# One-hot chunks for two tables at a time, and group products in two column tiles of 64

## The diff under test

One-hot chunks are made for a pair of tables in one instruction of 125 x 512, and each is announced and freed by itself; before, places in the ring were freed, and chunks announced, by whole tables. The ring holds 8 of the pair chunks, all of them made ahead, in place of 22 single chunks. A pair of tables now fills two PSUM banks, one for each table, and its products alternate between them. In `gram` one matmul covers two samples: 64 weight columns and 2 x 26 moving columns, of which the two diagonal blocks of 32 x 26 are used, and the copies out of PSUM take 32 partitions each, so that there are twice as many. `embT` has 32 rows for a sample in place of 27. The second half of `layer2` and the last part of `layer1` are put into the middle of the group products. The first loads of ids are cut in another way, and the load of ids for the second half (`load_cast(1, 1)`) is issued ahead of those of the top layers' weights.

```diff
-CHUNKS = [HOT_CH] * NH + [BIG_CH] * NB
 LOOKED = (8, 10, 10, 10, 10, 10, 10, 10)
-RING = 22
-EARLY = 3
+RING = 8
+EARLY = 2
...
+def pair_chunks(j):
+
+    return HOT_CH if 2 * j < NH else BIG_CH
+
+
+def chunks_before(k, j=0):
+    return sum(pair_chunks(i) for h in range(k) for i in range(LOOKED[h] // 2)) + sum(pair_chunks(i) for i in range(j))
...
-        embT = sb("embT", [D, 2, JT * SPG * SLOTS + 6])
-        onehot = sb("onehot", [128, RING, HALF], f32r)
+        embT = sb("embT", [D, 2, JT * SPG * ROWS + 2])
+        onehot = sb("onehot", [128, RING, 2, HALF], f32r)
...
+        HOT_PS = hot_ps + dots_ps
...
-        def dots_part(t, b, side):
+        def dots_part(t, b, s):
 
             at = t * JT + GPB * b
-            return dots[64 * side:64 * side + 64, :, at:at + GPB]
-
-        def dots_bank(tile, b, side):
-            v = DOTS_PS[tile][b % 4][64 * side:64 * side + 64, 0:GPB * 32].rearrange("p (g c) -> p c g", g=GPB)
-            return v[:, 0:COLS, :]
+            return dots[32 * s:32 * s + 32, :, at:at + GPB]
+
+        def dots_bank(tile, b, s):
+
+            v = DOTS_PS[tile][b % 4][32 * s:32 * s + 32, :].rearrange("p (g c) -> p c g", g=GPB)
+            return v[:, s % 2 * 32:s % 2 * 32 + COLS, :]
...
-            def hot(k, i):
-
-                j = i // 2
-                if i % 2 == 0 and j >= 2:
-                    pe.wait_ge(hot_in, 1 + copies_before(k) + j - 1)
-                if k and i in (0, 2):
-                    pe.wait_ge(dots_v, 2 * GB * k - 3 + j)
-                    pe.wait_ge(dots_a, 2 * GB * k - 3 + j)
-                if k == 0 or (k == 1 and i >= NH):
-                    pe.wait_ge(split_lo, NEEDS[i] + 1)
-                pe.wait_ge(onehot_ready, tables_before(k) + i + 1)
-                out = hot_ps[j % 2][:, (i % 2) * HALF:(i % 2 + 1) * HALF]
-                high, low = (hot_hi[:, i, :], hot_lo[:, i, :]) if i < NH else (big_hi[:, i - NH, :], big_lo[:, i - NH, :])
-                look_up(out, high, low, chunks_before(k, i), CHUNKS[i]).then_inc(hot_done, 1)
-
-            def look_up(out, high, low, at, count):
+            def hot(k, j):
+
+                if j >= 2:
+                    pe.wait_ge(hot_in, 2 + copies_before(k) + j - 1)
+                elif k:
+                    pe.wait_ge(dots_v, 2 * GB * k - 2 + 2 * j)
+                    pe.wait_ge(dots_a, 2 * GB * k - 2 + 2 * j)
+                if k == 0 or (k == 1 and j == NH // 2):
+                    pe.wait_ge(split_lo, NEEDS[j] + 1)
+                banks = HOT_PS[2 * (j % 2):2 * (j % 2) + 2]
+                small = 2 * j < NH
+                at, count = chunks_before(k, j), pair_chunks(j)
                 for c in range(count):
-                    for side, part in enumerate((high, low)):
-                        mm = nc.tensor.matmul(out, part[:, c * D:(c + 1) * D], onehot[0:HOT_K, (at + c) % RING, :],
-                                              start=(c == 0 and side == 0), stop=(c == count - 1 and side == 1))
-                return mm
+                    pe.wait_ge(onehot_ready, at + c + 1)
+                    for u, ps in enumerate(banks):
+                        for side in range(2):
+                            table = ((hot_hi, hot_lo) if small else (big_hi, big_lo))[side][:, 2 * j + u - (0 if small else NH), :]
+                            mm = nc.tensor.matmul(ps[:, 0:HALF], table[:, c * D:(c + 1) * D],
+                                                  onehot[0:HOT_K, (at + c) % RING, u, :],
+                                                  start=(c == 0 and side == 0), stop=(c == count - 1 and side == 1))
+                    mm.then_inc(hot_done, 1)
...
-            def gram(k, t):
+            def gram(k, t, between=None):
 
                 done = turned_before(GR * (t + 1))
                 if t == 1:
                     pe.wait_ge(turned_v, TURNS.count("v") * k + done[0])
                 pe.wait_ge(turned_a, TURNS.count("a") * k + done[1])
                 pe.wait_ge(dense_in, k + 1)
-                pe.wait_ge(hot_in, 1 + copies_before(k + 1))
+                pe.wait_ge(hot_in, 2 + copies_before(k + 1))
                 for b in range(GB):
+                    if b == GB // 2 and between:
+                        between()
                     u = t * GB + b
                     if u >= 4 or k:
                         pe.wait_ge(dots_v, 2 * GB * k + max(u - 3, GB if k == NHALF - 1 and t == 1 else 0))
                         pe.wait_ge(dots_a, 2 * GB * k + max(u - 3, GB if k == NHALF - 1 and t == 1 else 0))
                     for m in range(GPB):
-                        for s in range(SPG):
-                            one = ((GPB * b + m) * SPG + s) * SLOTS
-                            mm = nc.tensor.matmul(DOTS_PS[2 * k + t][b % 4][32 * s:32 * s + 32, m * 32:m * 32 + COLS],
-                                                  embT[:, t, one + 1:one + 1 + ROWS], embT[:, t, one:one + COLS],
-                                                  start=True, stop=True, tile_position=(0, 32 * s))
+                        for side in range(2):
+                            one = ((GPB * b + m) * SPG + 2 * side) * ROWS
+                            two = embT[:, t, one:one + 2 * ROWS].rearrange("d (s r) -> d s r", s=2)
+                            out = DOTS_PS[2 * k + t][b % 4][64 * side:64 * side + 64, m * 64:(m + 1) * 64]
+                            mm = nc.tensor.matmul(out.rearrange("p (s c) -> p s c", s=2)[:, :, 0:COLS],
+                                                  embT[:, t, one + 1:one + 1 + 2 * ROWS], two[:, :, 0:COLS],
+                                                  start=True, stop=True, tile_position=(0, 64 * side))
                     mm.then_inc(dots_full, 1)
...
-                layer2(p, 1, before, M1)
...
-                for n in range(LOOKED[k]):
-                    hot(k, n)
+                for j in range(LOOKED[k] // 2):
+                    hot(k, j)
                 if p < 0:
                     turn(k, 0, 0, GR)
                 else:
                     turn_and_layer2(k, 0, p, 1)
-                gram(k, 0)
+                gram(k, 0, None if p < 0 else lambda: layer2(p, 1, 1, M1))
                 if p >= 0:
                     layer3(p)
                 parts = [] if last else [(0, 2), (2, 4), (4, GR)]
                 for m in range(M1):
                     if m < len(parts):
                         turn(k, 1, *parts[m])
-                    layer1(q, m)
+                    if last or m < M1 - 1:
+                        layer1(q, m)
...
-                gram(k, 1)
+                gram(k, 1, None if last else lambda: layer1(q, M1 - 1))
...
             def hot_out(k, j):
-                act.wait_ge(hot_done, tables_before(k) + 2 * j + 2)
-                row = 1 + (NG + 2 * j if 2 * j < NH else NG - NB)
-                for t in range(2):
-                    v = hot_ps[j % 2][:, :].rearrange("d (f t j s) -> d t j s f", f=2, t=2, j=JT)
-                    out = copy(rows(t, row, 2), v[:, t])
+                act.wait_ge(hot_done, chunks_before(k, j + 1))
+                for u in range(2):
+                    row = 1 + (NG + 2 * j if 2 * j < NH else NG - NB) + u
+                    v = embT[:, :, 0:JT * SPG * ROWS].rearrange("d t (x r) -> d t x r", r=ROWS)
+                    out = copy(v[:, :, :, row], HOT_PS[2 * (j % 2) + u][:, 0:HALF].rearrange("d (t x) -> d t x", t=2))
                 out.then_inc(hot_in, 1)
 
             def turn_out(k, t, first, last):
@@ -735,7 +742,9 @@
                     if b in between:
                         between[b]()
                     act.wait_ge(dots_full, 2 * GB * k + t * GB + b + 1)
-                    copy(dots_part(t, b, 1), dots_bank(2 * k + t, b, 1)).then_inc(dots_a, 1)
+                    for s in (2, 3):
+                        out = copy(dots_part(t, b, s), dots_bank(2 * k + t, b, s))
+                    out.then_inc(dots_a, 1)
...
-                    i = table_of(chunk) - tables_before(k)
-                    c = chunk - chunks_before(k, i)
-                    old = chunk - RING
-                    if old == 0 or (old > 0 and table_of(old) != table_of(old - 1)):
-                        dve.wait_ge(hot_done, table_of(old) + 1)
-                    row = c if i < NH else HOT_CH + c
-                    out = nc.vector.tensor_scalar(onehot[0:HOT_K, chunk % RING, :], ids_cast[0:HOT_K, i * HALF:(i + 1) * HALF],
-                                                  row_id[0:HOT_K, row:row + 1], None, ALU.is_equal)
-                    if c == CHUNKS[i] - 1:
-                        out.then_inc(onehot_ready, 1)
+                    j = max(i for i in range(LOOKED[k] // 2) if chunks_before(k, i) <= chunk)
+                    c = chunk - chunks_before(k, j)
+                    if chunk >= RING:
+                        dve.wait_ge(hot_done, chunk - RING + 1)
+                    row = c if 2 * j < NH else HOT_CH + c
```

(103 more changed lines are left out.)

## The computation

```python
# batch 2048, 26 tables of 128 columns; 8 tables have 1000 rows, the others 1250, 12500 or 125000
e = stack([tbl_n[ids[:, n]] for n in range(26)], axis=1)       # (2048, 26, 128)
sd = einsum('bfd,bd->bf', e, dense)
ss = einsum('bfd,bgd->bfg', e, e)
z = concatenate([dense, sd, ss[:, iu, ju]], axis=1)             # iu, ju = triu_indices(26, k=1)
h = concatenate([z, dense], axis=1)                             # (2048, 607)
h = maximum(h @ W_top1 + b_top1, 0)                             # 512
h = maximum(h @ W_top2 + b_top2, 0)                             # 256
y = h @ W_top3                                                  # (2048, 1)
```

## The kernel as it stood

| | value |
|---|---|
| median of 3 runs | 430.66 us |
| profiled execution, its own time | 431.27 us |
| its span in the trace | 429.5 us |
| TensorE busy | 350.8 us (82%) |
| VectorE busy | 276.4 us (64%) |
| ScalarE busy | 144.6 us (34%) |
| GpSimd busy | 256.9 us (60%) |
| chain that ended last, by engine | TensorE 45%, VectorE 32%, issue 9%, GpSimd 8%, DMA 3%, ScalarE 2% |
| one-hot comparisons (L877) in that chain | 31% |

### One profiled run, no edit

How to read it: one execution, slowest core, us unless ns; L and a number is a source line. 1 busy time by engine, 2 the same in 40 slices (tenths; PEclk the granted TensorE clock), 3 DMA queues, 4 the chain that set the end, 5 groups by cost and what they waited for, 6 DMA issues and landing times.

```text
span 429.5 us, 14700 instructions
## 1 busy us (share of the span) xinstructions
PE 350.8 (82%) x6325; PEld 328.6 (77%) x6325; DVE 276.4 (64%) x859; ACT 144.6 (34%) x319; POOL 256.9 (60%) x268
## 2 busy tenths in 40 slices
PE   0667477878898798898898798988997898987977
PEld 0566277768788798788787698887997798887877
DVE  4997578963399436976299523985399544962223
ACT  2245332152322433234420624125511533124442
POOL 6777777777772577707776477715777477730000
PEclk9999888997899989999999988999999998999989
DMA  7977557342274024421274122631273323640000
GB/s 206 264 195 229 150 184 169 88 137 55 54 184 133 27 57 120 131 102 48 52 184 129 48 57 63 169 128 36 52 170 87 109 52 77 170 125 5 13 5 1
DMA packets 39245, 45.75 MB, mean 107 GB/s; under 512 B 26348, under 2 KB 30725, under 8 KB 39181
## 3 DMA queue, kind: packets, MB, share of 16 engines
q1 hardware_dynamic: 30861, 27.76, 23.1%
q0 software_dynamic: 8320, 17.06, 15.0%
HBM read 39.94 MB, written 4.85 MB: 104 GB/s over the span
## 4 chain that ended last, share of the span: by engine, by line
PE 45%; DVE 32%; issue 9%; POOL 8%; DMA 3%; ACT 2%; DVEq 0%; POOLq 0%
DVE onehot L877 31%; PE misc_ps L528 14%; PE hot_ps L446 9%; POOL emb L415 8%; PE turn_ps L464 6%; PE dots_ps L484 6%; PE hot_ps L484 5%; PE misc_ps L583 2%; DMA ids_cast<-ids_hot 2%; ACT embT L712 2%; DMA emb<-tbl,index 1%; PE hot_ps L528 1%; PE turn_ps L528 1%; PE turn_ps L506 0%; DMA index<-ids_tiles 0%
## 5 line engine op out<-in xcount | busy, mean ns | idle before, releaser
L415 POOL DMA_INDIRECT emb<-tbl,index x260 | 256.1, 985 | 122.6 <-issue 76.9
L877 DVE TENSOR_SCALAR onehot<-ids_cast,row_id 125x256 fp32r<-125x256 int32 x652 | 201.8, 380 | 22.5 <-PE hot_ps L446 15.5
L446 PE MATMUL hot_ps<-onehot,hot_hi 125*128 125x256 f32 x512 | 134.4, 299 | 26.8 <-DVE hot_lo L850 17.1
L446 PE MATMUL hot_ps<-onehot,hot_lo 125*128 125x256 f32 x512 | 129.8, 291 | 1.2 <-issue 1.2
L446 PEld LDWEIGHTS hot_ps<-onehot,hot_hi 125*128 125x128 f32 x512 | 102.4, 200 | 34.6 <-issue 21.1
L446 PEld LDWEIGHTS hot_ps<-onehot,hot_lo 125*128 125x128 f32 x512 | 102.5, 200 | 0.3 <-issue 0.3
L712 ACT ACTIVATE embT<-hot_ps 128x256 f32<-128x256 f32 x78 | 31.8, 485 | 143.7 <-PE hot_ps L446 135.3
L712 ACT ACTIVATE embT<-turn_ps 128x512 f32<-128x512 f32 (+1 forms) x64 | 36.8, 609 | 37.7 <-PE turn_ps L464 37.7
L464 PE MATMUL turn_ps<-ident,emb 128*128 128x128 f32 x260 | 40.3, 290 | 8.9 <-ACT embT L712 5.2
L484 PE MATMUL dots_ps<-embT 128*32 128x26 f32 x2048 | 31.5, 200 | 19.2 <-issue 18.4
L484 PEld LDWEIGHTS dots_ps<-embT 128*32 128x32 f32 x2048 | 26.4, 115 | 23.3 <-issue 21.0
(11 more groups left out here) (123 smaller groups left out, 399.5 us busy)
## 6 DMA issues: line engine op xcount, KB each, us to landing
ids_cast<-ids_hot SPq DMA_DIRECT2D x9, 896.0 KB
spill<-dots SPq DMA_DIRECT2D x28, 169.0 KB
emb<-tbl,index POOLq DMA_INDIRECT x260, 3.4
ids_cast<-ids_hot SPq DMA_DIRECT2D x8, 384.0 KB, 4.2
dots<-tbl SPq DMA_DIRECT2D x3, 448.0 KB
pairs_all<-tbl SPq DMA_DIRECT2D x3, 448.0 KB
dense<-dense_t SPq DMA_DIRECT2D x9, 128.0 KB, 5.2
h<-tbl SPq DMA_DIRECT2D x2, 448.0 KB
```

Of the source, the lines that this page charges most:

```text
L415: pool.indirect_dma_start(emb[:, t, n * D:(n + 1) * D], None, tables[table], bass.IndirectOffsetOnAxis(index[:, t, table:table + 1], 0)).t ...
L446: mm = nc.tensor.matmul(out, part[:, c * D:(c + 1) * D], onehot[0:HOT_K, (at + c) % RING, :], start=(c == 0 and side == 0), stop=(c == cou ...
L877: out = nc.vector.tensor_scalar(onehot[0:HOT_K, chunk % RING, :], ids_cast[0:HOT_K, i * HALF:(i + 1) * HALF], row_id[0:HOT_K, row:row + 1] ...
```

## Measured

Run time went down by 7.0%.

The changed kernel takes 402.6 us, the median of four runs (398.26 to 404.61), against 431.27 us for the kernel before beside it. The ratio is 0.930, with a 95% interval of 0.919 to 0.941. All ratios here are taken without the executions of a slower state of the chip (404.61 us in this case), so that they differ a little from the quotient of the medians. The profiled execution took 402.98 us, and its span is 401.2 us.

A forecast was written before the change was run, and what follows sets the result against it. One-hot comparisons were taken to pace the middle halves' lookups, with GpSimd's gathers close to the limit after the change. From 431 us, less 38 and 3, plus 6, it predicted 396 us, range 382 to 416 us.

The forecast's parts named there:

- The lookup stage goes from 25 to 22 us.: Middle halves' lookups: freeing and waiting by four matmuls, not 16 and 20, cuts the stage by 3 us.
- a wide comparison was put at 575 ns: VectorE in the lookup stage: 512-wide comparisons save one assumed 40 ns fixed cost; 34 take 19.6 us, hardly less work.
- The group products give 1.3 us a tile.: TensorE's group products, 5.2 us a tile: half the instructions mostly end a 1.5 us issue gap, 2.6 us a half.
- 5.5 us less in each of seven halves.: Lookup stage and group products together: a half loses about 5.5 us, and seven lose 38 us.
- the earlier load of ids: Load of ids for the second half, issued earlier: gives perhaps 3 us.
- a loss of 6 us was allowed for GpSimd: GpSimd's 32 gathers a half, 41 us, come close to limiting a 43 us half; 6 us added back.

## Afterwards

### Why the prediction was right, and where it was not

The prediction was 396 us, between 382 and 416 us; 402.6 us was measured. The direction, the size and the main mechanism were right; two of its terms missed in opposite directions and nearly cancelled, and a third was forecast where nothing came. That a middle half fell by 5.3 us, so near the 5.5 us forecast, is therefore luck in part.

**The main cause** is the hand-off of one-hot chunks. Before, VectorE began the 62 comparisons that weren't made ahead only when a whole table had been multiplied, 3.3 us after the group products, and TensorE got the last table as a whole, 2.66 us of products after the last comparison: a lookup stage of 25.2 us around 19.2 us of comparisons (24.8 us in the mean of four middle halves). When only the hand-off was changed in the kernel before, chunk by chunk and with nothing else of the change, the stage took 20.4 us (20.8 us in the mean) and the kernel 408.37 us, beside 435.87 us: a ratio of 0.932, where the whole change gives 0.930. VectorE's comparisons were the same in that run; only the two ends of the stage went, in which the two engines did not work side by side. The rest of the change gains in the middle halves (a step of 43.7 us, not the 45.5 us of that run) and loses it again at the start, where the third half's point comes at 139.8 us and not at 135.9 us.

**"The lookup stage goes from 25 to 22 us."** It went to 20.3 us. The mechanism held, and the size was off: a wide comparison was put at 575 ns and took 404 ns back to back, so that TensorE's 168 products, 120 ns each, became the only limit. The 575 ns rest on an assumed fixed cost of 40 ns, for which the rows of the kernel before show nothing (and twice 309 ns less 40 ns is 578 ns). The wide form saves 214 ns against two narrow ones. This step gave 4.5 us a half in the mean, not 3 us. But the hand-off alone gave 4.0 us of it with narrow comparisons and the old ring of 22 chunks. The width showed its worth only beside the smaller ring and the doubled copies: with each wide comparison made as two narrow ones in the changed kernel, the stage took 23.5 us and the kernel 414.33 us, since TensorE had to follow VectorE at 604 ns a pair chunk.

**"The group products give 1.3 us a tile."** This step failed. The gap in TensorE's issue did go (21.4 us of idle in the whole run before, 0.9 us after), and a tile takes 4.0 us, not 5.2 us. But the products without the gap are slower now (4.0 us against 3.7 us), so that with 21.4 us of gaps over 16 tiles the change is worth some 1.0 us a tile, an estimate. There are also twice as many copies, which stand in a new chain through ScalarE and VectorE ahead of layer 1; TensorE waited for its end for 2.9 us in the whole run. The step from one middle half to the next fell by 5.3 us, of which the lookup stage gave 4.5 us: all the rest gave 0.8 us, or 1.8 us against the run with the hand-off alone, where 2.6 us were forecast. What it gave seems to have come in part through the clock, of which the prediction said nothing: two of the four middle steps of before ran at a granted clock of 0.97 and 0.93 and took 50.0 and 51.6 us, the other two at 1.00 took 47.8 and 46.9 us, and in the changed kernel, without gaps, all ran at 1.00. With the old group products put back into the changed kernel it took 406.43 us, in a scatter (398.68 to 410.68 us) in which 4 us can't be told from none.

**"5.5 us less in each of seven halves."** In the middle halves it was 5.3 us. In what lies ahead of the third half's transposes it was 2.4 us in all, where two halves and the earlier load of ids, put at 3 us, should have given some 14 us, and a loss of 6 us was allowed for GpSimd over the whole run. What failed here is that allowance, which was put on the wrong mechanism: GpSimd was seen as a limit by its count of gathers (32 in 41 us), at their old speed. The wide comparisons make the gathers themselves slower. Back to back they stretched one gather to 6.03 us (usually 0.95 us), the second half's gathers were done at 105.6 us and not 92.2 us, and TensorE waited. With narrow comparisons in the first two halves alone the kernel took 396.98 us and reached the third half's point 6.6 us earlier. So the early load of ids gained little as it stood. In the second half TensorE's lookups began later, at 66.1 us and not at 60.0 us, because the group products ahead of them had waited for gathers; they ended at 86.3 us, and at 87.9 us before, and behind them TensorE waited for gathers again.

In the middle halves the gathers keep up by a hair: they are 1.34 us apart, 43 us a half, beside a half of 43.7 us. That is the likely reason why the place of the layers' products inside the group products is worth so much. With them put back the kernel took 415.89 us: VectorE came to its comparisons later, made the first half of them up without pauses, and a gather of 5.24 us fell in that time; gathers then held 56% of the chain that ended last, 13% in the changed kernel. That the later start is the cause of the longer gather is read from the two traces; with single copies as well, the long gathers were gone, at 409.9 us.

The Trainium skill, page SBUF — State Buffer, section "Who interferes with whom", says that VectorE in a mode that uses both of its ports keeps GpSimd from the port pair which they share, and that such instructions as `tensor_scalar` can enter that mode. The wide comparisons here bear that out in part: one gather took 6.03 us beside 34 of them back to back, as long as 15 comparisons, but the others of that stretch took 1.03 to 1.28 us. The narrow ones don't bear it out: beside 62 of them back to back, in 19.3 us, the gathers took 0.95 us as they do alone. No run here shows which mode either ran in.

### What to carry to other kernels

Where one engine fills a ring for another, look at the two ends of the stage first: what the producer waits for before its first item, and what the consumer still has to do after the last. Here they held some 4 of 25 us that could go, and per-chunk semaphores took them away with no work saved and no other change. Before making an instruction wider, ask what runs beside it on the engines that it can hold up, and count that engine's slack at the new pace; a wide form is for the stages in which it is needed.

### What the runs showed of the hardware

- A comparison of int32 ids with a row number took 309 ns for 125 x 256 and 404 ns for 125 x 512, both back to back: twice the elements for 95 ns more. One wide instruction takes the place of two narrow ones (618 ns) at a third less. Whether both run at one rate per element no run shows.
- Wide comparisons hold the indirect DMA of GpSimd up. Where they ran back to back, 404 ns apart, one gather in the stretch took 6.03 us and the others 1.03 to 1.28 us; with the layers' products put back, six halves had one of 4.05 to 7.62 us. Where TensorE paced them, 456 to 462 ns apart in the mean, gathers took 0.94 to 1.28 us, and 0.94 to 0.96 us beside narrow ones.
- A gap of TensorE costs more than itself. In the run with the hand-off alone, behind 1.78 us of issue, 8 transposes took 1.18 us and the 12 products after them 2.56 us, where the same took 0.88 and 1.43 us from 221.12 us on. The windows of that run:

```profile
221.12:224.00 2.88, 2.88 (x28) 2.88 (x26) 2.88 (x12) 1.97 (x5) 1.35 (x2) 1.00 0.85 319
230.20:231.90 1.70, 0.00 (x0) 0.02 (x1) 0.85 (x3) 0.06 (x1) 1.36 (x2) 1.00 0.17 43
232.70:236.44 3.74, 3.74 (x22) 3.74 (x21) 1.64 (x5) 0.68 (x1) 2.83 (x4) 0.57 0.19 48
```

  The granted clock was 1.00 up to and through the gap and 0.57 behind it, in the main the lower of its two levels (1.2 of 2.4 GHz). Not every gap was followed by that: behind one of 1.67 us in the same run the 168 lookups took 20.38 us, at 1.00. Why the gaps sit at the group products, and why they go with the new form, no run shows. The queue that brings instructions moved 0.82 MB in the kernel before and 0.56 MB in the changed one, which would fit instructions that come too slowly; that was not tested.
